# Two decoder layers on one core: three stages rebuilt, and the normalisation, maxima and weight rounding of the quantised feed-forward moved into the recurrence

**Profile.** One profiled execution on the slowest core, in us unless ns is written; L12 is line 12 of the kernel. 1 busy time (PEld: TensorE's weight loads), 2 busy tenths in 40 slices (PEclk: granted clock), 3 DMA queues, 4 the chain that ended last, 5 costly groups with the idle time before them and its releaser, 6 DMA issues. The chain is left out here.

```text
span 1591.1 us, 31337 instructions
## 1 busy us (share of the span) xinstructions
PE 1241.6 (78%) x10843; PEld 954.9 (60%) x10843; DVE 1263.3 (79%) x3527; ACT 876.6 (55%) x1803; POOL 582.3 (37%) x790
## 2 busy tenths in 40 slices
PE   0889999999996999985577878749999999525423
PEld 0857778878874777763465656627777777412213
DVE  6569999999983999983446455359999999569986
ACT  0646666656653555541344535458999999544423
POOL 3015454554542555540001011146666666100013
PEclk9989999999997999995578778859999999756655
DMA  4100000000001000004000000000000000000002
GB/s 110 30 1 2 2 2 1 2 2 1 1 2 43 23 21 22 21 1 162 1 2 2 2 2 2 2 14 14 15 14 14 14 14 14 14 0 0 0 27 79
DMA packets 30253, 27.67 MB, mean 17 GB/s; under 512 B 3837, under 2 KB 27296, under 8 KB 30115
## 3 DMA queue, kind: packets, MB, share of 16 engines
q1 hardware_dynamic: 27728, 23.70, 5.1%
q10 hardware_dynamic: 2386, 2.15, 0.4%
HBM read 21.65 MB, written 4.19 MB: 16 GB/s over the span
## 5 line engine op out<-in xcount | busy, mean ns | idle before, releaser
L1038 POOL TENSOR_TENSOR g_var_eps<-g_mv,g_eps 128x8 f32<-128x8 f32 x8 | 1.6, 205 | 284.3 <-DVE g_mv L1289 284.3
L620 DVE SCALAR_TENSOR_TENSOR a_cv<-a_pad,a_convh,a_th 128x256 f32<-128x256 f32 x128 | 76.3, 618 | 2.8 <-ACT a_th L404 2.6
L518 PEld LDWEIGHTS a_p<-a_xdt,a_mix 64*64 64x64 f32 x2048 | 62.5, 135 | 26.0 <-issue 26.0
L1539 PE MATMUL d_p<-d_hc,e_gate_up 128*128 128x256 f32 x256 | 70.2, 397 | 1.8 <-ACT d_hc L1490 0.8
L330 POOL TENSOR_TENSOR a_xdt<-a_xt,a_edt 128x448 f32<-128x448 f32 x32 | 31.0, 970 | 110.5 <-ACT a_xt L418 110.5
L1555 PE MATMUL d_p<-e_down,d_mm 128*128 128x128 f32 x512 | 70.4, 280 | 1.3 <-DVE d_mm L1639 1.3
L1546 PE MATMUL d_p<-d_hc,e_gate_up 128*128 128x256 f32 x256 | 69.5, 394 | 0.1
L492 PE MATMUL a_p<-a_mix,a_after 128*128 128x512 f32 x128 | 68.5, 617 | 0.8 <-ACT a_mix L410 0.8
L518 PE MATMUL a_p<-a_xdt,a_mix 64*64 64x28 f32 x2048 | 65.9, 217 | 2.3 <-POOL a_xdt L330 2.3
L1299 DVE TENSOR_SCALAR c_chosen<-c_p 128x512 f32<-128x512 f32 x32 | 39.7, 1265 | 34.9 <-PE c_p L1140 34.9
L639 DVE TENSOR_TENSOR a_mix<-a_mix,a_gm 128x512 f32<-128x512 f32 x64 | 65.4, 1064 | 1.1
(11 more groups left out here) (293 smaller groups left out, 4313.0 us busy)
## 6 DMA issues: line engine op xcount, KB each, us to landing
b_ctxT<-in_ctxT SPq DMA_DIRECT2D x32, 128.0 KB, 2.0
c_f<-in_f SPq DMA_DIRECT2D x4, 1024.0 KB, 12.7
d_ctxT<-in_ctxT SPq DMA_DIRECT2D x32, 128.0 KB, 2.0
out_x<-g_X SPq DMA_DIRECT2D x16, 256.0 KB, 2.3
a_w_in<-in_w_in SPq DMA_DIRECT2D x1, 516.0 KB
c_result<-in_wvT ACTq DMA_DIRECT2D x1, 512.0 KB, 5.2
c_result<-in_wout ACTq DMA_DIRECT2D x1, 512.0 KB, 7.3
e_gate_up<-in_gate_up SPq DMA_DIRECT2D x1, 512.0 KB, 5.7
```

The costliest lines, as they stand in the source:

```text
L518: ins = pe.matmul(flat(lo[:, :, :])[rows, at:at + HP], mix[rows, h, j, q, :], xdt[rows, h, j, HP * q:HP * q + HP], start=True, stop=True)
L620: dve.scalar_tensor_tensor(dst[:, h, c, :].rearrange("p (b s) -> p b s", b=BPT), pad[:, h, c, :, q:q + SEQ], convh[:, c, q:q + 1], src[:, ...
L1539: ins = pe.matmul(flat(half(lo, c)), gu[:, 2 * n + c, :], hc[:, h, 1, :], start=True, stop=True)
```

**Starting point.**

| what | before |
|---|---|
| median of the runs | 1594.99 us |
| the profiled execution's own time, and its span | 1592.87 us, 1591.1 us |
| busy: TensorE, VectorE, ScalarE, GpSimd | 78%, 79%, 55%, 37% |
| load and statistics | 0 to 43 us |
| normalising, transposing, dt inputs, softplus | 43 to 94 us |
| recurrence stage ends | 1375 us |
| set-up of the quantised stage | 1375 to 1419 us |
| hidden loop | 1419 to 1517 us |
| down loop and stores | 1519 to 1591 us |

**Computes.**

```python
x = x + L0_attn(layernorm(x))      # state-space block: projections, conv, scan, gate
x = x + L0_xattn(layernorm(x), ctx_1024)
x = x + L0_ffn(layernorm(x))       # expert choice
x = x + L1_attn(layernorm(x))      # the recurrence, and its own feed-forward
x = x + L1_xattn(layernorm(x), ctx_1024)   # here a fixed projection of ctx
x = x + L1_ffn(layernorm(x))       # quantised feed-forward

# L1_attn, the part rebuilt
a = sigmoid(lin(h, w_a) + decay_bias)
input_signal = sqrt(clip(1.0 - a * a, 1e-08)) * (sigmoid(lin(h, w_i)) * lin(h, w_v))
cum_decay = exp(cumsum(log(clip(a, 1e-10)))) # per chunk of 64
rec = cum_decay * cumsum(input_signal / clip(cum_decay, 1e-10))

# L1_ffn, 352 hidden channels
def act_fake_quant(x, clip_factor):        # the maximum is over the whole tensor
    scale = sigmoid(clip_factor) * max(abs(x)) / 127
    return clip(round(x / scale), -128, 127) * scale
def weight_fake_quant(w):                  # one scale per row
    scale = max(abs(w), axis=1) / 127
    return clip(round(w / scale), -128, 127) * scale
xq = act_fake_quant(x, clip_x)
gate, up = xq @ weight_fake_quant(w_gate).T, xq @ weight_fake_quant(w_up).T
h = act_fake_quant(silu(gate) * up, clip_down)
out = h @ weight_fake_quant(w_down).T
```

**Patch.** The load stage is gone. Its loads and statistics are a woven prologue of the state-space stage, in 16 groups of four blocks, in which ScalarE normalises three blocks of each group and VectorE one. The transposed blocks are written once instead of twice.

In the recurrence VectorE no longer writes the normalised block `xr` (ScalarE does) and no longer applies two guards. The term `log(e - 1) + log(e + 1)` becomes one logarithm of a product that GpSimd forms. Added are the quantised stage's normalisation (`n1` and `n2` on GpSimd), its maximum (`xm` on VectorE), and, ahead of the first tile, the scales and the rounding of its weights on VectorE. All tick numbers are new.

The quantised stage keeps the clip scales, the transposes of the weights and the two loops, now woven and written out. The hidden loop uses `Silu` on ScalarE and one product on VectorE in place of `Tanh` and two products. Rounding is done by ScalarE in the hidden loop, and by ScalarE for one tile in three in the down loop. `hid` is stored tile by tile, in one piece for each.

```diff
-def load_phase(nc, G, d):            # x in four parts, bn_stats, bn_aggr, rstd; bias split
...
 def ssd_phase(nc, G, d):
+    GROUP = 4
+    GROUPS = NSUB // GROUP
+    RING = 3
+    FIRST = {"st": 0, "ag": 100, "ve": 140, "rs": 175, "sh": 290, "xnd": 300, "xna": 320, "T": 420, "cp": 480,
+             "dtm": 560, "dti": 640}
...
         def _(sp):
-            for dst, n in ((w_in, "w_in"), (dtb, "dt_bias")):
-                sp.dma_start(dst[:, :], d[n]).then_inc(s_first, 16)
+            for q in range(8):
+                sp.dma_start(G.X[:, 8 * q:8 * q + 8, :], x_view[:, 8 * q:8 * q + 8, :]).then_inc(s_xin[q], 16)
...
         def _(act):
+            act.dma_start(G.ident[:, :], d["ident"]).then_inc(s_ident, 16)
+            for dst, n in ((w_in, "w_in"), (dtb, "dt_bias")):
+                act.dma_start(dst[:, :], d[n]).then_inc(s_first, 16)
...
+                if k == FIRST["xna"]:
+                    act.wait_ge(s_sh, g + 1)
+                    need(act, s_T, g - RING + 1)
+                    for j in range(1, GROUP):
+                        n = g * GROUP + j
+                        ins = act.activation(xn[:, g % RING, j, :], G.X[:, n, :], ACT.Identity, scale=rstd[:, n:n + 1],
+                                             bias=shift[:, n:n + 1])
+                    ins.then_inc(s_xna, 1)
+                if k == FIRST["cp"]:
+                    act.wait_ge(s_T, g + 1)
+                    act.activation(xnT[:, g * GROUP * P:(g + 1) * GROUP * P], flat(pb[h][0][:, :, :]),
+                                   ACT.Copy).then_inc(s_xnT, 1)
...
         def _(pe):
+            pe.wait_ge(s_ident, 16)
             pe.wait_ge(s_first, 32)
...
+                    for j in range(GROUP):
+                        ins = pe.transpose(pb[h][0][:, j, :], xn[:, g % RING, j, :], G.ident[:, :])
...
 def recurrence_phase(nc, G, d):
...
                 if k == AT["less"]:
+                    need(pool, s_l2, t - WAYS + 1)
                     need(pool, s_s, t + 1)
-                    pool.tensor_scalar(less[:, h, :], e[:, h, :], -1.0, 1e-12, ALU.add, ALU.max).then_inc(s_less, 1)
+                    pool.tensor_tensor(less[:, h, :], e[:, h, :], e[:, h, :], ALU.mult).then_inc(s_less, 1)
+                if k == AT["p"]:
+                    need(pool, s_less, t + 1)
+                    pool.tensor_scalar(less[:, h, :], less[:, h, :], -1.0, LESS_GUARD, ALU.add, ALU.max).then_inc(s_prod, 1)
-                if k == AT["t1"]:
-                    pool.tensor_tensor(l2[:, h, :], l2[:, h, :], l3[:, h, :], ALU.add).then_inc(s_rest, 1)
...
+                if k == AT["n1"]:
+                    need(pool, s_mv, t + 1)
+                    pool.tensor_tensor(norm[:, subs, :], G.X[:, subs, :], per_token(G.mv[:, subs, 0]),
+                                       ALU.subtract).then_inc(s_n1, 1)
+                if k == AT["n2"]:
+                    need(pool, s_n1, t + 1)
+                    need(pool, s_rstd, t + 1)
+                    pool.tensor_tensor(norm[:, subs, :], norm[:, subs, :], per_token(rstd[:, subs]), ALU.mult).then_inc(s_n2, 1)
...
+                if k == AT["xr"]:                        # on ScalarE, was on VectorE
+                    need(act, s_T2, t - WAYS + 1)
+                    for j in range(SUBS):
+                        n = t * SUBS + j
+                        ins = act.activation(xr[:, h, j, :], G.X[:, n, :], ACT.Identity, scale=r12[:, n:n + 1],
+                                             bias=shift[:, n:n + 1])
+                    ins.then_inc(s_xr, 1)
...
                 if k == AT["l2"]:
-                    act.activation(l2[:, h, :], less[:, h, :], ACT.Ln, bias=two[:, :]).then_inc(s_l2, 1)
-                if k == AT["l3"]:
-                    act.activation(l3[:, h, :], less[:, h, :], ACT.Ln).then_inc(s_l3, 1)
+                    act.activation(l2[:, h, :], less[:, h, :], ACT.Ln, scale=2.0 ** -SHRINK).then_inc(s_l2, 1)
...
         def _(dve):
+            dve.wait_ge(G.s_qw, 80)
+            chunks = [G.w32[:, k, c, :] for k in range(2) for c in range(3)] + [G.wd32[:, :]]
+            for n, w in enumerate(chunks):
+                ins = dve.tensor_reduce(G.amax[:, n:n + 1], w, AX.X, ALU.max, apply_absolute_value=True)
...
+            for w, n in zip(chunks, range(7)):
+                dve.tensor_scalar(w, w, G.winv[:, n:n + 1], MAGIC, ALU.mult, ALU.add).then_inc(s_wq, 1)
...
-                if k == AT["lg"]:
-                    dve.tensor_scalar(lg[:, h, :], l1[:, h, :], GUARD, None, ALU.min).then_inc(s_lg, 1)
-                if k == AT["low"]:
-                    dve.tensor_scalar(lg[:, h, :], cs[:, h, :], GUARD, None, ALU.min).then_inc(s_low, 1)
...
+                if k == AT["xm"]:
+                    need(dve, s_n2, t + 1)
+                    dve.tensor_reduce(G.xmax[:, t:t + 1], norm[:, t * SUBS:t * SUBS + SUBS, :], AX.XY, ALU.max,
+                                      apply_absolute_value=True).then_inc(s_xmax, 1)
...
 def quantised_ffn_phase(nc, G, d):
-        hid = m.sb("hid", [P, NC_, NSUB * P])
+        hid = m.sb("hid", [P, NTILE, NC_, TILE])
...
-            with act.Fori(0, NTILE) as t:
-                for j in range(SUBS):
-                    s = t * SUBS + j
-                    ins = act.activation(norm[:, s, :], G.X[:, s, :], ACT.Identity, scale=rstd[:, bass.ds(s, 1)],
-                                         bias=shift[:, bass.ds(s, 1)])
...
+                if k == AT["round"]:
+                    need(act, s_clp, t - 1)
+                    act.activation(q32[:, t % 2, :], wide(norm[:, t * SUBS:t * SUBS + SUBS, :]), ACT.Identity,
+                                   scale=sinv[:, 0:1], bias=magic[:, :]).then_inc(s_round, 1)
...
-                        act.activation(th[0:k, h, c % 2, :], flat(pb[h][(1, 3, 1)[c]])[0:k, :], ACT.Tanh,
-                                       scale=hs[0:k, c:c + 1]).then_inc(s_th, 1)
+                    if k == AT[f"s{c}"]:
+                        act.wait_ge(s_gu[c], t + 1)
+                        act.activation(silu[:, c, :], flat(pg[c][0][:, :, :]), ACT.Silu,
+                                       scale=gs[:, c:c + 1]).then_inc(s_silu[c], 1)
...
+                if k == DOWN["ract"] and on_act(t):      # t % 3 == 1
+                    need(act, s_hq, t - DEEP + 1)
+                    act.activation(y2[t % DEEP], wide(hid[:, t, :, :]), ACT.Identity, scale=sinv[:, 1:2],
+                                   bias=magic[:, :]).then_inc(s_ract, 1)
+                if k == DOWN["cast"]:
+                    act.wait_ge(s_hcl, t + 1)
+                    need(act, s_out, t - 1)
+                    act.activation(wide(hq[:, t % 2, :, :]), y2[t % DEEP], ACT.Copy, bias=-MAGIC).then_inc(s_hq, 1)
...
+                    if k == AT[f"h{c}"]:
+                        dve.wait_ge(s_silu[c], t + 1)
+                        dve.scalar_tensor_tensor(hid[:, t, c, :], silu[:, c, :], us[:, c:c + 1],
+                                                 flat(pg[c][1][:, :, :]), ALU.mult, ALU.mult).then_inc(s_hid[c], 1)
+                if k == AT["peak"]:
+                    dve.tensor_reduce(hmax[:, t:t + 1], wide(hid[:, t, :, :]), AX.X, ALU.max,
+                                      apply_absolute_value=True).then_inc(s_peak, 1)
```

More of the change, by code:

```diff
@@ L67, in walk, with weave @@
     round_of(ROUNDS, False, True)
-def weave(lag, at, step):
+def weave(lag, at, step, tiles=NTILE):
     last = max(at.values())
     due = set(at.values())
-    for now in range((NTILE - 1) * lag + last + 1):
-        for t in range(max(0, (now - last + lag - 1) // lag), min(NTILE, now // lag + 1)):
+    for now in range((tiles - 1) * lag + last + 1):
+        for t in range(max(0, (now - last + lag - 1) // lag), min(tiles, now // lag + 1)):
             if now - t * lag in due:
@@ L294, in ssd_phase @@
         s_eps, s_rstd = m.sem("eps"), m.sem("rstd")
-        s_xn, s_T, s_xnT, s_keep, s_dtm, s_rdt = (m.sem(n) for n in ("xn", "T", "xnT", "keep", "dtm", "rdt"))
+        s_xin = [m.sem(f"xin{q}") for q in range(8)]
+        s_ident, s_rows, s_split = m.sem("ident"), m.sem("rows"), m.sem("split")
+        s_exp, s_st0, s_mv0, s_eps0, s_rs0, s_sh = (m.sem(n) for n in ("exponent", "st0", "mv0", "eps0", "rs0", "sh"))
+        s_xnd, s_xna, s_T, s_xnT, s_dtm, s_rdt = (m.sem(n) for n in ("xnd", "xna", "T", "xnT", "dtm", "rdt"))
         s_ym2, s_ydp = m.sem("ym2"), m.sem("ydp")
@@ L322, in _, with first @@
         def _(pool):
+            pool.memset(G.mhalf[:, :], -0.5).then_inc(s_exp, 1)
+            pool.memset(G.eps[:, :], LN_EPS).then_inc(s_exp, 1)
+            pool.wait_ge(s_exp, 2)
+            def first(k, g, h):
+                subs = slice(g * GROUP, g * GROUP + GROUP)
+                if k == FIRST["ve"]:
+                    pool.wait_ge(s_mv0, g + 1)
+                    pool.tensor_tensor(G.var_eps[:, subs], G.mv[:, subs, 1], G.eps[:, 0:GROUP], ALU.add).then_inc(s_eps0, 1)
+                if k == FIRST["rs"]:
+                    pool.wait_ge(s_eps0, g + 1)
```

(150 more changed lines are left out.)

416 lines of the change are left out of this document (142 added, 274 removed), and 12 rows, old and new, of the table AT.

**Forecast.** Priced stage by stage between barriers, with VectorE bounding the hidden loop: start minus 32, recurrence minus 3, set-up minus 33, hidden loop minus 28, down loop minus 20, sum minus 116 us, about 1480 us, between 1455 and 1508.

**Outcome.** The kernel now needs 7.0% less time.

| what | before | after |
|---|---|---|
| median of the runs | 1594.20 us (four) | 1484.20 us (1481.14 to 1486.11, four) |
| ratio of after to before | | 0.9304, 95% interval 0.9282 to 0.9326 |
| profiled execution: own time, span | 1592.87, 1591.1 us | 1484.15, 1482.2 us |

The time fell by 110 us, and 1480 us was forecast. The next table follows the two profiles by stage. A stage goes from the start of its first computing instruction to the end of its last. The set-up ends where VectorE's first product of the hidden loop begins, and that loop ends with the last maximum.

What follows compares the result with a forecast made beforehand.

Steps and rivals of the forecast that it cites:

- the start: Load and state-space stages: overlapping loading and statistics with TensorE's work starts the state-space steps near 62 us instead of 94, minus 32 us.
- the recurrence: Recurrence: tiles fall to about 9.2 us, minus 9 us over 32 tiles; weight rounding and longer tail give back 6: minus 3 us.
- the hidden loop: Quantised stage's hidden loop: Silu and rounding on ScalarE cut VectorE from 6.1 to about 4.3 us per tile, minus 28 us.
- the set-up: Before the hidden loop: normalisation and maxima leave; of 44 us some 11 remain for clip loads, sigmoid and scales, minus 33 us.
- The strongest way to the other side: Recurrence: GpSimd, slowed by VectorE's traffic, paces it at 13 us a tile, losing over 112 us, about 1600 us; slower: 0.02.
- The down loop: Quantised stage's down loop: a third of roundings go to ScalarE, buffers deepen, about 2.7 us per tile with fill, minus 20 us.

**Why the prediction was right in its total, and where it was wrong.**

The forecast was 1480 us, between 1455 and 1508, and the time is 1484.20 us against 1594.20 before. That the total came so close is partly luck: the start brought 14 us less than forecast and the recurrence 12 us more, and a loss of 7 us in the expert-choice stage, which the forecast lacks, was nearly made good by 5 us more in the hidden loop.

**The main cause, as forecast.** Most of the gain comes from the quantised feed-forward, in which the work that stood in a row in the set-up moved away and VectorE, which bounds the two loops, got less to do. It fell from 211.5 to 130.0 us, 81.5 of the 109 us by which the profiled span fell. Two parts of it were isolated.
- The normalisation and the maxima stood in a row in its set-up. Put back there alone, they make the set-up 42.5 instead of 13.0 us and shorten the recurrence by only 4.2 us. The forecast said 33 us for the set-up and 30.4 were measured. The kernel with them put back took 0.9488 of the time of before, against 0.9304.
- In the hidden loop VectorE made two products for each of three channel blocks. `Silu` on ScalarE makes the first of the two needless, three of 682 ns per tile. With `Tanh` and two products put back alone the loop takes 101.1 instead of 66.5 us, and the kernel 0.9567 of the time of before. The forecast said 28 us for this loop, and 33.3 were measured; a tile takes 4.2 us where 4.3 were forecast. The rounding that went to ScalarE was forecast to help as well. The loop with it, woven and with the old products, is no faster than the old one (101.1 against 99.8 us), but that order makes VectorE wait for its own results, some 9 us by the estimate from its timeline, which hides what the moved rounding is worth. It was not tried alone.

**The start brought 14 us less.** The forecast let the state-space steps start near 62 us instead of 94, because TensorE's 44 us of work would follow the first arrival of x without a gap. TensorE did begin early, at 10.8 us where 12 were estimated. The step that failed is that it would then never wait. In each of the 16 groups it transposes, stands 0.69 us while ScalarE copies the result, and only then multiplies, 11 us in all. The steps started at 73.0 us instead of 93.5, so this step missed 11.5 us. The other 3 us are no part of the start: the steps themselves took 396.4 us where they had taken 393.6, and between 391.8 and 396.4 in the eight profiles. In their first 50 us TensorE was granted 0.83 of its clock (a mean of two levels, 1.0 or 2.4 GHz and 0.5 or 1.2 GHz) in the kernel after, 0.86 in the first profile of before and 0.97 in the second, which had 391.8. With the next group's transpose placed ahead of the products the steps start at 65.5 us. The timed runs of that kernel show no gain (0.9315 of before, against 0.9304), but they come from another chip, on which the same comparison sets three other kernels 4 to 7 us above what their stages account for. So this explains the stage and is not a gain that was shown in the time.

**The recurrence brought 12 us more.** It was forecast to lose 9 us by shorter tiles and to give back 6 by the weight rounding and a longer tail, and it lost 14.7 us (a second profile of the kernel before has 337.0 us for it instead of 335.1). Both terms were off. A tile fell from 9.53 to 8.97 us (means of 20 tiles), and 9.2 had been expected, from too high a sum for ScalarE, which is busy for 8.9 us per tile. The give-back was 2.6 us: the first tile's product of scan and decay starts at 20.2 instead of 19.5 us, since VectorE rounded the weights while it waited for that tile, and 22.4 instead of 20.5 us follow on the last tile's. That ScalarE would become the bound is right: with the normalisation and the maxima of the quantised stage taken out again VectorE drops to 46.4 of 50 us and waits for ScalarE in every tile, ScalarE stays at 49.7, and a tile still takes 8.87 us. TensorE, at 48.8, is close behind it. Of ScalarE's time 2.57 us per tile are two table loads (ACT_TABLE_LOAD) of 1283 ns. What the two guards, the one logarithm less and the normalisations on ScalarE are each worth was not tried alone.

**The strongest way to the other side** was that GpSimd, with two passes more and slowed by VectorE, would pace the recurrence at 13 us a tile. It is busy for 40.15 of 50 us, and ScalarE is fuller. The slowing goes both ways and is small: the first of the two passes takes 790 ns in the full recurrence and 612 in its last two tiles, and a convolution step on VectorE 565 ns with the passes and 476 without them.

**The down loop, nearly right for the wrong reason.** It fell by 17.8 us where 20 were forecast. The forecast took 1807 ns for a rounding and 952 for a clip, and the loop had 1161 and 1489. (With a third of the roundings gone its own numbers give 2.84 us of VectorE per tile, not the 2.7 that it states; 2.96 were measured.) The rounding got faster because its input is now one run. The clip got slower because GpSimd's add keeps VectorE out: with the add cut to 8 of 128 columns the clip takes 959 ns and the loop 39.6 us instead of 50.5. VectorE's busy time in the loop fell only from 53.2 to 47.3 us, so 12 of the 17.8 us are idle time of VectorE that went. What the third of the roundings on ScalarE and the deeper buffers are worth was not tried alone.

**The expert-choice stage** was forecast at no change and costs 6.8 us. TensorE's mean granted clock in it was 0.70 instead of 0.74. Two profiles of before show 317 us and six of after and its variants 320.5 to 327.4, so it is no accident of one execution. What lowers the clock is open.

**What to carry to other kernels.**

A maximum over everything is worth collecting in the stage that produces its input: behind an engine that is already full it cost 4 us here, and alone in front of a loop 30. Price a loop by its fullest engine and count instructions there; and in a new order look at which of them stand right behind the one whose result they need, since that ate what the moved rounding had saved. Ahead of giving VectorE a faster form of an instruction, look at what GpSimd does beside it, since the time it takes from the one may come back at the other.

**What the runs showed of the hardware.**

- VectorE's fp32 `tensor_scalar` over 1536 elements takes 1.00 us with its input in one run and 1.80 us with the input in three separate runs of 512. The Trainium skill, "VectorE: DVE Perf Modes", section "Mode 2×_2P — use both read ports for one tensor", allows this two-port mode where the outermost dimension is even, or odd and equal in input and output. The trace agrees for the fast form, one run of 1536 in and out. The slow form reads 3 separate runs and writes 3 that touch; by the rule it is slow if that output counts as one run, which no run here shows.
- In the down loop a fast VectorE instruction and GpSimd's add take turns. The add takes 1.27 us alone and 1.92 to 1.98 in all 13 cases in which it meets a fast rounding or a clip, the clip 0.95 alone and 1.91 when it begins beside the add; beside a slow rounding the add still takes 1.27. The Trainium skill, "SBUF — State Buffer", section "Who interferes with whom", describes a port pair that these two engines share as an exclusive lock, taken by VectorE in its two-port modes. The timelines agree: each ends about its own length after the other.
- The profile counts such a wait as busy time of the waiting instruction. VectorE shows 50.00 of 50 us in the recurrence, and 46.4 with GpSimd's two passes and one maximum gone, though the tile is only 0.10 us shorter. That is 8.97 against 8.2 us per tile, of which the maximum is 0.41; the rest is, by this estimate, mostly the 0.09 us that each of three convolution steps takes longer beside the passes.
- A VectorE instruction over 512 columns that needs the result of the one right ahead of it begins 0.04 us after its end (48 pairs of products; a maximum over 1536 columns, 0.13 us), and one that doesn't need it 0.08 us before its end.
